# Segment softmaxes of a graph network: seam loads ahead of the row loads, all subtractions on VectorE

## Chip, core and metric

One core of one Trainium2 chip runs the whole kernel in one launch. The metric is the device time of a run in microseconds (us), as the median of several runs.

## What is computed

Two graph layers over 6,250 nodes of 128 features and 206,250 edges. In each, every edge gets a few scores (8 heads in the first layer, 4 in the second), the scores are turned into softmax weights over all edges of the same segment, and the weighted edge values are summed per node. The part that the change touches is the softmax:

```python
seg_max = jax.ops.segment_max(scores, src, num_segments=n)
exps = jnp.exp(scores - seg_max[src])
denom = jax.ops.segment_sum(exps, src, num_segments=n)
a = exps / denom[src]
...
m = jax.ops.segment_max(alpha, seg, num_segments=S)
alpha_exp = jnp.exp(alpha - m[seg])
denom = jax.ops.segment_sum(alpha_exp, seg, num_segments=S)
w = alpha_exp / denom[seg]
```

In the first softmax a segment is a source node; in the second, a pair of edge type and destination node.

## The kernel before

The edges are sorted by segment and lie in DRAM tables, padded to 212,480 rows. Each large stage is a block of its own, with a barrier of all engines behind it, so a stage that ends earlier lets everything behind it start earlier. The two softmaxes are two calls of `segment_softmax`, the first (8 heads, rows of 16 floats, table `scores`) between the edge scores and the first weighted sums, the second (4 heads, rows of 8 floats out of `by_dst`, results to `alphas`) between the scatter by destination and the second weighted sums.

Inside `segment_softmax` each of the 128 partitions holds a run of 1,660 consecutive rows, all columns, in `data`; column h is a strided view with a step of 16 or 8 floats. A segment can cross from one partition to the next, so the two "seams" are needed: `seg_before`, the segment number of the last row of the partition before, and `seg_behind`, that of the first row of the partition behind, 127 single numbers each, fetched by two DMAs of SyncE's queue. VectorE fills both with -1 first (`filled`).

The order is written out by hand, engine by engine:

- **Opening.** SyncE issues the rows in four parts (L1095), in the second softmax then `heads_of` (L1100, after GpSimd has placed all its entries, L1432), then the two seams (L1102, L1104). VectorE compares neighbours part by part (L1180), waits for the seams (L1182, L1183), makes masks (L1184 to L1187), and in the second softmax waits for `heads_of` and begins at L1205. In the first softmax ScalarE's program begins with clearing `heads_of` and `by_dst` for the second layer (L1415, then a loop over L645), and it takes up the softmax only when these have landed.
- **Peaks.** Per head VectorE scans forward (L1226) and backward (L1229) into `whole_seg[h % 2]`, the maximum of the segment for every row; GpSimd subtracts it from column h in place (L1119, `shifted`), and ScalarE takes the exponential (L1145).
- **Partial sums.** VectorE turns `link` and both masks into zeros and ones (L1233, L1235), marks self edges in the first softmax (L1238), and multiplies and sums twice per head (L1243); then the carries between partitions go through TensorE.
- **Logarithms.** Per head VectorE scans forward (L1249), adds one column (L1252) and scans backward (L1254) to the segment's total. ScalarE's order is: exponential of head h + 2 (L1151), logarithm of total h (L1158), then, when GpSimd has subtracted it in place (L1123, `normed`), the final exponential of head h (L1161). Logarithm and exponential each need a table load.
- SyncE stores the whole of `data` when all heads are done (L1109).

The lines that set who waits for whom:

```python
pool.wait_ge(peak_ready, h + 1)      # L1118, subtraction L1119
wait(dve, shifted, h - 1)            # before the backward scan of peaks
act.wait_ge(shifted, h + 1)          # before the exponential
pool.wait_ge(log_ready, h + 1)       # L1122, subtraction L1123
wait(dve, normed, h - 1)             # before the backward scan of totals
act.wait_ge(normed, h + 1)           # before the final exponential
```

Of the kernel before, what the change touches and what calls it, by code (L numbers as in the profile page):

```python
# [20 lines left out]
ALU = mybir.AluOpType  # L21
# [3 lines left out]
P = 128  # L25
# [45 lines left out]
def wait(engine, semaphore, value):  # L71

    if isinstance(value, int) and value <= 0:
        return
    engine.wait_ge(semaphore, value)


def gnn_kernel(nc, x, src, dst, edge_attr, edge_type, Wq, Wk, Wv, Wek, Wev, Wexp, Wout, bout, W_rel, attn, out):
# [27 lines left out]
    RUN = NPOS // P  # L106
# [22 lines left out]
    def sb(stack, shape, dtype=F32):  # L129
        names[0] += 1  # L130
        return stack.enter_context(nc.sbuf_tensor(f"sb{names[0]}", list(shape), dtype))
# [7 lines left out]
    def sem(name):  # L139
        names[0] += 1  # L140
        spent.append(nc.alloc_semaphore(f"{name}_{names[0]}"))
        return spent[-1]
# [58 lines left out]
    with ExitStack() as st:  # L201
# [9 lines left out]
        with nc.Block() as block:  # L211

            @block.sync
            def _(sp):
                sp.wait_ge(cleared, 3)
                for t, given in zip(ids, (src, dst, edge_type)):
                    for a, b in ((0, CUT), (CUT, P - 1)):
                        sp.dma_start(t[a:b, :],
                                     given[a * COLS:b * COLS].rearrange("(p c) -> p c", p=b - a)).then_inc(ids_loaded, 16)
# [141 lines left out]
    with ExitStack() as st:  # L361
# [4 lines left out]
        h = sb(st, [P, SLOTS, D])  # L366
# [673 lines left out]
    def segment_softmax(table, width, heads, seg, with_self, beside=None, heads_too=False):  # L1040
# [3 lines left out]
        in_runs = source.rearrange("(p t) c -> p t c", p=P)  # L1044
# [3 lines left out]
        with ExitStack() as st:  # L1048
            data = sb(st, [P, RUN, width])
            seg_before = sb(st, [P, 1])  # L1050
            seg_behind = sb(st, [P, 1])
# [4 lines left out]
            whole_seg = [sb(st, [P, RUN]) for _ in range(2)]  # L1056
# [13 lines left out]
            filled = sem("filled")  # L1070
            loaded = [sem(f"loaded{k}") for k in range(PARTS_IN)]
            seams_loaded = sem("seams_loaded")
# [6 lines left out]
            peak_ready = sem("peak_ready")  # L1079
            shifted = sem("shifted")  # L1080
# [5 lines left out]
            log_ready = sem("log_ready")  # L1086
            normed = sem("normed")
            weights_ready = sem("weights_ready")
            cuts = [RUN * k // PARTS_IN for k in range(PARTS_IN + 1)]
            with nc.Block() as block:  # L1090

                @block.sync
                def _(sp):
                    for k in range(PARTS_IN):
                        sp.dma_start(data[:, cuts[k]:cuts[k + 1], :], in_runs[:, cuts[k]:cuts[k + 1], :]  # L1095
                                     ).then_inc(loaded[k], 16)
                    if heads_too:
                        sp.wait_ge(heads_early, EARLY * R * 16)
                        sp.wait_ge(heads_late, (WINDOWS - EARLY) * R * 16)
                        sp.dma_start(head[:, :, :], heads_of.rearrange("(p t) h -> p t h", p=P)).then_inc(head_loaded, 16)  # L1100
                    sp.wait_ge(filled, 1)
                    sp.dma_start(seg_before[1:P, :], in_runs[0:P - 1, RUN - 1, seg:seg + 1],  # L1102
                                 allow_slow_non_contiguous=True).then_inc(seams_loaded, 16)
                    sp.dma_start(seg_behind[0:P - 1, :], in_runs[1:P, 0, seg:seg + 1],  # L1104
                                 allow_slow_non_contiguous=True).then_inc(seams_loaded, 16)
                    if with_self:
                        sp.wait_ge(self_ready, 1)
                    sp.wait_ge(weights_ready, heads)
                    sp.dma_start(flat, data[:, :, :].rearrange("p t c -> p (t c)")).then_inc(stored, 16)  # L1109
                    sp.wait_ge(stored, 16)  # L1110

                @block.gpsimd
                def _(pool):
                    if heads_too:
                        for w in range(EARLY, WINDOWS):
                            place_heads(pool, w, heads_late)
                    for h in range(heads):
                        pool.wait_ge(peak_ready, h + 1)  # L1118
                        pool.tensor_tensor(data[:, :, h], data[:, :, h], whole_seg[h % 2][:, :],  # L1119
                                           ALU.subtract).then_inc(shifted, 1)  # L1120
                    for h in range(heads):
                        pool.wait_ge(log_ready, h + 1)  # L1122
                        pool.tensor_tensor(data[:, :, h], data[:, :, h], whole_seg[h % 2][:, :],  # L1123
                                           ALU.subtract).then_inc(normed, 1)

                @block.tensor
                def _(pe):
# [37 lines left out]
                def _(dve):  # L1165
                    done = [0]

                    def then(instruction):
                        done[0] += 1
                        instruction.then_inc(step, 1)  # L1170
                        dve.wait_ge(step, done[0])

                    v = nc.vector
# [14 lines left out]
                    def carries(turn, n, start, op):  # L1188

                        v.tensor_copy(ends[:, 2, :], through[:, n, 0:1].to_broadcast([P, heads]))  # L1190
                        v.tensor_copy(ends[:, 3, :], through[:, n, 1:2].to_broadcast([P, heads])).then_inc(ends_ready, 1)
                        dve.wait_ge(ends_turned, turn + 1)
                        then(v.tensor_copy(ends_t[:, :, :], ps_ends[:, :, :]))
                        v.tensor_tensor_scan(chain[:, 0, :], ends_t[:, 2, :], ends_t[:, 0, :], start, op[0], op[1])
                        v.tensor_tensor_scan(chain[:, 1, ::-1], ends_t[:, 3, ::-1], ends_t[:, 1, ::-1], start,
                                             op[0], op[1])
                        then(v.memset(carry_t[:, :, :], start))
                        v.tensor_copy(carry_t[:, 0, 1:P], chain[:, 0, 0:P - 1])
                        v.tensor_copy(carry_t[:, 1, 0:P - 1], chain[:, 1, 1:P]).then_inc(carry_ready, 1)
                        dve.wait_ge(carry_turned, turn + 1)  # L1200
                        then(v.tensor_copy(carry[:, :, :], ps_carry[:, :, :]))
# [23 lines left out]
                    for h in range(heads):  # L1225
                        then(v.tensor_tensor_scan(scanned_f[:, :], same_f, data[:, :, h], carry[:, 0, h:h + 1],  # L1226
                                                  ALU.add, ALU.max))
                        wait(dve, shifted, h - 1)
                        v.tensor_tensor_scan(whole_seg[h % 2][:, ::-1], link[:, RUN:0:-1], scanned_f[:, ::-1],  # L1229
                                             carry[:, 1, h:h + 1], ALU.add, ALU.max).then_inc(peak_ready, 1)  # L1230
                        dve.wait_ge(peak_ready, h + 1)

                    v.tensor_scalar(link[:, :], link[:, :], 0.5 * LOW, None, ALU.is_gt)  # L1233
                    for k in range(2):
# [5 lines left out]
                    for h in range(heads):  # L1240
# [3 lines left out]
                                                        ALU.mult, ALU.mult, accum_out=ends[:, k, h:h + 1]))  # L1244
                        v.sem_inc(summed, 1)
                    carries(heads_too + 1, 1, 0.0, (ALU.mult, ALU.add))
                    for h in range(heads):
                        dve.wait_ge(exponent, heads + h + 1)
                        v.tensor_tensor_scan(scanned_f[:, :], same_f, grown[h % 2][:, :], carry[:, 0, h:h + 1],  # L1249
                                             ALU.mult, ALU.add).then_inc(scanned, 1)  # L1250
                        dve.wait_ge(scanned, h + 1)
                        then(v.tensor_tensor(onward[:, h:h + 1], scanned_f[:, RUN - 1:RUN], carry[:, 1, h:h + 1], ALU.add))  # L1252
                        wait(dve, normed, h - 1)
                        v.tensor_tensor_scan(whole_seg[h % 2][:, ::-1], link[:, RUN:0:-1], scanned_f[:, ::-1],  # L1254
                                             onward[:, h:h + 1], ALU.mult, ALU.max).then_inc(total_ready, 1)
                        dve.wait_ge(total_ready, h + 1)

    def weighted_sums(total, value_rows, weight_rows, width, heads, key, window, n, self_column=None):

# [170 lines left out]
    def place_heads(pool, w, placed):  # L1430
        for r in range(R):
            pool.indirect_dma_start(  # L1432
                heads_of[:, :], bass.IndirectOffsetOnAxis(ap=head_at[:, w * R + r:w * R + r + 1], axis=0),
                dst_score[:, w, r * H1:(r + 1) * H1], None, bounds_check=NPOS - 1,
                oob_is_err=False).then_inc(placed, 16)

    with ExitStack() as sums:
# [5 lines left out]
        with ExitStack() as st:  # L1443
# [17 lines left out]
            h = sb(st, [P, NEAR, D])  # L1461
# [330 lines left out]
```

## Time and profile before

| | |
|---|---|
| median of 3 runs | 9234.03 us (9226.04 to 9235.82) |
| profiled execution, its own time | 9237.02 us |
| its span, first to last instruction | 9234.7 us |
| busy: PE, DVE, ACT, POOL | 7541.1, 6122.6, 4250.0, 5470.5 us |
| first softmax (L1095 issued to L1109 issued) | 4863.0 to 5225.4 us |
| second softmax (the same lines) | 8240.2 to 8603.7 us |
| POOL L1119, L1123 | 12 instructions each, 5252 and 5436 ns on average |

Times are read from the start of the span. PE is TensorE, DVE VectorE, ACT ScalarE, POOL GpSimd, SP SyncE; a q behind a name is the engine's sequencer, which issues DMAs. In a timeline row the first number is the start in us, the second the duration, the last (x1, x2) how many instructions were merged, and in brackets stands how long the engine was idle before and what ended that.

### The profile page before, as it was taken

How to read it: one execution, taken by the hardware profiler on the slowest of the kernel's cores; microseconds unless marked ns; L12 is line 12 of the kernel's file. 1: busy time of each engine (PE TensorE's matmuls, PEld its weight loads, DVE VectorE, ACT ScalarE, POOL GpSimd, SP SyncE). 2: the span in 40 equal slices, each digit the busy share in tenths (PEclk: the TensorE clock that was granted, in tenths of full speed). 3: DMA queues.
4: the chain of work that ended last, by engine and by line, in shares of the span. 5: the costliest groups of instructions: out<-in, count | busy, mean ns of one | idle time of the engine just before them, and what ended most of it. 6: DMA issues, size and time to landing. Idle time of an engine off the chain costs nothing. (4 is left out here: it accounts for less than half of the span.)

```text
span 9234.7 us, 235694 instructions
## 1 busy us (share of the span) xinstructions
PE 7541.1 (82%) x63857; PEld 6752.2 (73%) x63858; DVE 6122.6 (66%) x11420; ACT 4250.0 (46%) x13592; POOL 5470.5 (59%) x5734
## 2 busy tenths in 40 slices
PE   6999999999979999999990188988888888830598
PEld 4669999999968888888880177687777777730477
DVE  9989989998965555555547699743333333316899
ACT  0127777777753333333330699622222222210798
POOL 1127777777777777777771222467777777772000
PEclk8889999999989999999995599899999999975799
DMA  6853333333338888888884277322222222254688
GB/s 184 253 147 102 101 103 105 105 104 105 105 105 216 219 220 218 219 219 219 219 198 113 108 230 229 96 52 58 58 58 58 58 58 58 58 47 28 172 225 211
DMA packets 2007469, 1256.88 MB, mean 136 GB/s; under 512 B 915094, under 2 KB 1812971, under 8 KB 2006352
## 3 DMA queue, kind: packets, MB, share of 16 engines
q1 hardware_dynamic: 1323810, 560.82, 24.3%
q0 software_dynamic: 218688, 558.73, 19.7%
q10 hardware_dynamic: 464878, 136.17, 6.5%
q8 instruction: 48, 0.79, 0.0%
q14 instruction: 45, 0.37, 0.0%
HBM read 751.42 MB, written 507.05 MB: 136 GB/s over the span
## 5 line engine op out<-in xcount | busy, mean ns | idle before, releaser
L1666 POOL DMA_INDIRECT by_dst<-sb x1660 | 1683.4, 1014 | 528.1 <-issue 505.5
L701 POOL DMA_INDIRECT by_src<-sb x1612 | 1609.2, 998 | 544.0 <-issue 460.1
L1692 PE MATMUL ps<-sb 128*128 x13280 | 1601.2, 279 | 367.0 <-ACT sb L1714 366.4
L919 POOL DMA_INDIRECT sb<-kv_table,sb x1660 | 1573.9, 948 | 522.4 <-issue 458.6
L1692 PEld LDWEIGHTS ps<-sb 128*128 128x128 f32 x13280 | 1526.1, 190 | 456.2 <-issue 456.2
L1403 PE MATMUL ps<-sb 128*128 128x128 f32 x7488 | 1085.3, 288 | 340.9 <-DVE sb L1377 195.4
L1403 PEld LDWEIGHTS ps<-sb 128*128 128x128 f32 x7488 | 909.9, 192 | 516.1 <-DVE sb L1377 419.3
L796 PE MATMUL ps<-sb 128*128 128x49 f32 (+1 forms) x6448 | 1265.1, 311 | 0.0
L980 DVE TENSOR_TENSOR sb<-sb,ps 128x1024 f32<-128x1024 f32 x415 | 506.7, 1221 | 1005.4 <-DMA sb<-kv_table,sb 995.3
L796 PEld LDWEIGHTS ps<-sb 128*128 128x128 f32 x6448 | 1023.6, 201 | 8.6 <-issue 1.8
L1727 DVE TENSOR_SCALAR sb<-sb 128x512 f32<-128x512 f32 x1660 | 695.3, 482 | 432.7 <-ACT sb L1706 353.9
L1010 PE MATMUL ps<-sb 128*128 128x256 f32 x3320 | 817.6, 389 | 120.0 <-DVE sb L980 113.9
L726 ACT ACTIVATE sb<-ps 128x245 f32<-128x245 f32 x1612 | 599.1, 372 | 517.2 <-PE ps L780 468.9
L1709 ACT ACTIVATE sb<-sb 128x16 f32<-128x16 f32 x415 | 90.3, 218 | 1543.1 <-DMA by_dst<-sb 1543.1
L1010 PEld LDWEIGHTS ps<-sb 128*128 128x128 f32 x3320 | 599.6, 190 | 260.4 <-issue 188.2
L799 PE MATMUL ps<-sb 128*128 128x49 bf16 (+1 forms) x3224 | 699.6, 217 | 0.0
L1733 DVE TENSOR_SCALAR sb<-sb 128x4 f32<-128x4 f32 x415 | 70.5, 170 | 883.2 <-DMA by_dst<-sb 883.2
L780 PE MATMUL ps<-sb 128*128 128x49 bf16 (+1 forms) x3224 | 634.6, 285 | 18.7 <-issue 15.9
L1377 DVE TENSOR_TENSOR sb<-sb 128x512 f32<-128x512 f32 x936 | 642.9, 687 | 0.0
L1334 ACT ACTIVATE sb<-sb 128x128 f32<-128x128 f32 x1872 | 634.7, 386 | 0.0
L947 ACT ACTIVATE sb<-ps 128x512 f32<-128x512 f32 x415 | 247.8, 597 | 803.5 <-PE ps L1025 801.3
L741 ACT ACTIVATE sb<-sb 128x196 f32<-128x196 f32 x1612 | 571.7, 361 | 0.6 <-DVE sb L834 0.6
(236 smaller groups left out, 15399.6 us busy)
## 6 DMA issues: line engine op xcount, KB each, us to landing
sb<-values SPq DMA_DIRECT2D x468, 256.0 KB, 2.8
sb<-by_dst SPq DMA_DIRECT2D x468, 256.0 KB, 3.4
by_src<-sb POOLq DMA_DIRECT2D x83, 1360.0 KB, 17.4
sb<-by_src SPq DMA_DIRECT2D x415, 272.0 KB
values<-sb ACTq DMA_DIRECT2D x415, 256.0 KB
sb<-in_edge_attr SPq DMA_DIRECT2D x381, 256.0 KB
sb<-kv_table,sb POOLq DMA_INDIRECT x1660
by_dst<-sb POOLq DMA_INDIRECT x1660
```

The source lines that it names most:

```text
L701: pool.indirect_dma_start(by_src[:, :], bass.IndirectOffsetOnAxis(ap=index[:, slot, j:j + 1], axis=0), rows[:, slot, j, :], None, bounds_c ...
L780: last = nc.tensor.matmul(ps_table[:, keys_of[n]], hot[:, slot, :, n * TILES + j], hot_hi[:, slot, keys_of[n], j], start=False, stop=True, ...
L796: nc.tensor.matmul(found_of(slot, n, j), hot_t[:, slot % BANKS, n, j, :], table[:, slot % BANKS, j, keys_of[n]], start=True, stop=False, s ...
L799: last = nc.tensor.matmul(found_of(slot, n, j), same[:, slot % 2, n, j, :], ones_bf[:, 0:width], start=False, stop=True, skip_group_check= ...
L919: pool.indirect_dma_start(kv[:, slot, j, :], None, kv_table[:, :], bass.IndirectOffsetOnAxis(ap=target[:, slot, j:j + 1], axis=0)).then_in ...
L1010: last = nc.tensor.matmul(ps_kv[:, j, :], edge_t[:, slot % BANKS, j * P:(j + 1) * P], w_e[:, :, :].rearrange("p a d -> p (a d)"), start=Tr ...
L1334: last = a.activation(distance[:, slot % BANKS, j, :], count1[:, :], ACT.Abs, bias=minus_key[:, slot % BANKS, j:j + 1])
L1377: v.tensor_tensor(by_head, by_head, columns(slot)[:, :, 0:heads].unsqueeze(3) .to_broadcast([P, TILES, heads, D // heads]), ALU.mult).then ...
L1403: last = nc.tensor.matmul(ps_sum[slot % BANKS][:, 0:D], pick[:, slot % PICKS, j, :], value[:, slot, j, :], start=(j == 0), stop=(j == TILE ...
L1666: pool.indirect_dma_start(by_dst[:, :], bass.IndirectOffsetOnAxis(ap=index[:, slot, j:j + 1], axis=0), rows[:, slot, j, :], None, bounds_c ...
L1692: last = nc.tensor.matmul(ps_feat[slot % 2][:, j, 0:FEAT], pick[:, slot % 2, t, j * P:(j + 1) * P], features[:, bass.ds(w[j], 1), t, :].re ...
L1727: last = v.tensor_scalar(pick[:, slot % 2, t, :], sources[:, slot % BANKS, :], row1[:, t:t + 1], None, ALU.is_equal)
```

## The change

Both seam loads are issued before the four parts of the rows, behind the wait for `filled`. The 24 subtractions leave GpSimd's program; VectorE does them: that of the peaks right behind the backward scan of the same head, that of the logarithms one head late (`divide(h - 1)` behind the scans of head h), the last one behind the loop. GpSimd's program holds nothing for the first softmax, and only the placing of `heads_of` for the second.

```diff
--- before.py
+++ after.py
@@ -1091,6 +1091,11 @@
 
                 @block.sync
                 def _(sp):
+                    sp.wait_ge(filled, 1)
+                    sp.dma_start(seg_before[1:P, :], in_runs[0:P - 1, RUN - 1, seg:seg + 1],
+                                 allow_slow_non_contiguous=True).then_inc(seams_loaded, 16)
+                    sp.dma_start(seg_behind[0:P - 1, :], in_runs[1:P, 0, seg:seg + 1],
+                                 allow_slow_non_contiguous=True).then_inc(seams_loaded, 16)
                     for k in range(PARTS_IN):
                         sp.dma_start(data[:, cuts[k]:cuts[k + 1], :], in_runs[:, cuts[k]:cuts[k + 1], :]
                                      ).then_inc(loaded[k], 16)
@@ -1098,30 +1103,17 @@
                         sp.wait_ge(heads_early, EARLY * R * 16)
                         sp.wait_ge(heads_late, (WINDOWS - EARLY) * R * 16)
                         sp.dma_start(head[:, :, :], heads_of.rearrange("(p t) h -> p t h", p=P)).then_inc(head_loaded, 16)
-                    sp.wait_ge(filled, 1)
-                    sp.dma_start(seg_before[1:P, :], in_runs[0:P - 1, RUN - 1, seg:seg + 1],
-                                 allow_slow_non_contiguous=True).then_inc(seams_loaded, 16)
-                    sp.dma_start(seg_behind[0:P - 1, :], in_runs[1:P, 0, seg:seg + 1],
-                                 allow_slow_non_contiguous=True).then_inc(seams_loaded, 16)
                     if with_self:
                         sp.wait_ge(self_ready, 1)
                     sp.wait_ge(weights_ready, heads)
                     sp.dma_start(flat, data[:, :, :].rearrange("p t c -> p (t c)")).then_inc(stored, 16)
                     sp.wait_ge(stored, 16)
 
-                @block.gpsimd
-                def _(pool):
-                    if heads_too:
+                if heads_too:
+                    @block.gpsimd
+                    def _(pool):
                         for w in range(EARLY, WINDOWS):
                             place_heads(pool, w, heads_late)
-                    for h in range(heads):
-                        pool.wait_ge(peak_ready, h + 1)
-                        pool.tensor_tensor(data[:, :, h], data[:, :, h], whole_seg[h % 2][:, :],
-                                           ALU.subtract).then_inc(shifted, 1)
-                    for h in range(heads):
-                        pool.wait_ge(log_ready, h + 1)
-                        pool.tensor_tensor(data[:, :, h], data[:, :, h], whole_seg[h % 2][:, :],
-                                           ALU.subtract).then_inc(normed, 1)
 
                 @block.tensor
                 def _(pe):
@@ -1229,6 +1221,8 @@
                         v.tensor_tensor_scan(whole_seg[h % 2][:, ::-1], link[:, RUN:0:-1], scanned_f[:, ::-1],
                                              carry[:, 1, h:h + 1], ALU.add, ALU.max).then_inc(peak_ready, 1)
                         dve.wait_ge(peak_ready, h + 1)
+                        v.tensor_tensor(data[:, :, h], data[:, :, h], whole_seg[h % 2][:, :],
+                                        ALU.subtract).then_inc(shifted, 1)
 
                     v.tensor_scalar(link[:, :], link[:, :], 0.5 * LOW, None, ALU.is_gt)
                     for k in range(2):
@@ -1244,6 +1238,12 @@
                                                         ALU.mult, ALU.mult, accum_out=ends[:, k, h:h + 1]))
                         v.sem_inc(summed, 1)
                     carries(heads_too + 1, 1, 0.0, (ALU.mult, ALU.add))
+
+                    def divide(h):
+                        dve.wait_ge(log_ready, h + 1)
+                        v.tensor_tensor(data[:, :, h], data[:, :, h], whole_seg[h % 2][:, :],
+                                        ALU.subtract).then_inc(normed, 1)
+
                     for h in range(heads):
                         dve.wait_ge(exponent, heads + h + 1)
                         v.tensor_tensor_scan(scanned_f[:, :], same_f, grown[h % 2][:, :], carry[:, 0, h:h + 1],
@@ -1254,6 +1254,9 @@
                         v.tensor_tensor_scan(whole_seg[h % 2][:, ::-1], link[:, RUN:0:-1], scanned_f[:, ::-1],
                                              onward[:, h:h + 1], ALU.mult, ALU.max).then_inc(total_ready, 1)
                         dve.wait_ge(total_ready, h + 1)
+                        if h >= 1:
+                            divide(h - 1)
+                    divide(heads - 1)
 
     def weighted_sums(total, value_rows, weight_rows, width, heads, key, window, n, self_column=None):
```

SyncE's queue in the second softmax, before (the rows, `heads_of`, the two seams, the store):

```order
L1095 DMA sb<-by_dst 128x415x8 x4
L1100 DMA sb<-heads_of 128x6640
L1102 DMA sb<-by_dst 127x1
L1104 DMA sb<-by_dst 127x1
L1109 DMA alphas<-sb 128x13280
```

and now:

```order
L1095 DMA sb<-by_dst 127x1
L1097 DMA sb<-by_dst 127x1
L1100 DMA sb<-by_dst 128x415x8 x4
L1105 DMA sb<-heads_of 128x6640
L1109 DMA alphas<-sb 128x13280
```

The seams went from behind the rows and `heads_of` to the front; the order of the rest is kept.

VectorE at the start of the logarithms of the first softmax, before (a scan prints as SCALAR_TENSOR_TENSOR; sb214 is `data`, sb217 `link`, sb220 `scanned_f`, sb221 and sb222 the two `whole_seg`, sb223 and sb224 the two `grown`, sb230 `carry`, sb231 `onward`):

```order
L1249 SCALAR_TENSOR_TENSOR sb220<-sb217,sb230,sb223 128x1660
L1252 TENSOR_TENSOR sb231<-sb220,sb230 128x1
L1254 SCALAR_TENSOR_TENSOR sb221<-sb217,sb231,sb220 128x1660
L1249 SCALAR_TENSOR_TENSOR sb220<-sb217,sb230,sb224 128x1660
L1252 TENSOR_TENSOR sb231<-sb220,sb230 128x1
L1254 SCALAR_TENSOR_TENSOR sb222<-sb217,sb231,sb220 128x1660
L1249 SCALAR_TENSOR_TENSOR sb220<-sb217,sb230,sb223 128x1660
L1252 TENSOR_TENSOR sb231<-sb220,sb230 128x1
L1254 SCALAR_TENSOR_TENSOR sb221<-sb217,sb231,sb220 128x1660
```

and now:

```order
L1249 SCALAR_TENSOR_TENSOR sb220<-sb217,sb230,sb223 128x1660
L1252 TENSOR_TENSOR sb231<-sb220,sb230 128x1
L1254 SCALAR_TENSOR_TENSOR sb221<-sb217,sb231,sb220 128x1660
L1249 SCALAR_TENSOR_TENSOR sb220<-sb217,sb230,sb224 128x1660
L1252 TENSOR_TENSOR sb231<-sb220,sb230 128x1
L1254 SCALAR_TENSOR_TENSOR sb222<-sb217,sb231,sb220 128x1660
L1244 TENSOR_TENSOR sb214<-sb214,sb221 128x1660
L1249 SCALAR_TENSOR_TENSOR sb220<-sb217,sb230,sb223 128x1660
L1252 TENSOR_TENSOR sb231<-sb220,sb230 128x1
L1254 SCALAR_TENSOR_TENSOR sb221<-sb217,sb231,sb220 128x1660
```

Behind the scans of head 1 stands the subtraction of head 0, which reads `whole_seg` 0, then the scans of head 2, which write it again.

## Rows read from the trace of the kernel before

**Rows 1.** Head of the page.

```profile
span 9234.7 us, 235694 instructions
```

**Rows 2.** Timeline, opening of the first softmax.

```profile
4862.99 2.20 SPq L1095 DMA_DIRECT2D sb<-scores  x4
...
4865.59 32.16 SPq L1104 DMA_DIRECT2D sb<-scores  x1
...
4898.00 0.85 DVE L1180 TENSOR_TENSOR sb<-sb 128x415 f32<-128x415 f32 x1 [7.27 <-DMA sb<-scores]
...
4914.16 0.16 DVE L1182 TENSOR_TENSOR sb<-sb 128x1 f32<-128x1 f32 x1 [15.31 <-DMA sb<-scores]
```

**Rows 3.** Timeline, ScalarE, clearing and first exponentials of the first softmax.

```profile
4864.86 203.79 ACTq L645 DMA_DIRECT2D by_dst<-sb  x102
...
5070.17 5.96 ACT L1145 ACTIVATE sb<-sb 128x1660 f32<-128x1660 f32 x2
```

**Rows 4.** Timeline, VectorE, peaks and masks of the first softmax.

```profile
4974.61 3.67 DVE L1226 TENSOR_TENSOR_SCAN sb<-sb 128x1660 f32<-128x1660 f32 x1
...
4993.57 8.07 DVE L1226 TENSOR_TENSOR_SCAN sb<-sb 128x1660 f32<-128x1660 f32 x1
...
5064.52 1.03 DVE L1233 TENSOR_SCALAR sb<-sb 128x1661 f32<-128x1661 f32 x1
...
5065.46 6.33 DVE L1235 TENSOR_SCALAR sb<-sb 128x1660 f32<-128x1660 f32 x2
...
5071.82 3.07 DVE L1238 TENSOR_TENSOR sb<-sb 128x1660 f32<-128x1660 f32 x1
...
5074.70 1.98 DVE L1243 SCALAR_TENSOR_TENSOR sb<-sb 128x1660 f32<-128x1660 f32 x1
```

**Rows 5.** Timeline, GpSimd, one subtraction among the peaks.

```profile
4993.61 4.55 POOL L1119 TENSOR_TENSOR sb<-sb 128x1660 f32<-128x1660 f32 x1 [3.56 <-DVE sb L1229]
```

**Rows 6.** Timeline, ScalarE, final exponentials of the first softmax.

```profile
5186.03 3.19 ACT L1161 ACTIVATE sb<-sb 128x1660 f32<-128x1660 f32 x1 [3.98 <-POOL sb L1123]
...
5211.06 3.34 ACT L1161 ACTIVATE sb<-sb 128x1660 f32<-128x1660 f32 x1 [3.39 <-POOL sb L1123]
...
5221.96 3.33 ACT L1161 ACTIVATE sb<-sb 128x1660 f32<-128x1660 f32 x1 [3.37 <-POOL sb L1123]
```

**Rows 7.** Timeline, GpSimd, subtractions among the logarithms.

```profile
5195.08 5.17 POOL L1123 TENSOR_TENSOR sb<-sb 128x1660 f32<-128x1660 f32 x1 [9.08 <-ACT sb L1158]
...
5217.37 4.56 POOL L1123 TENSOR_TENSOR sb<-sb 128x1660 f32<-128x1660 f32 x1 [6.34 <-ACT sb L1158]
```

**Rows 8.** Timeline, VectorE, first scan and column add of the logarithms.

```profile
5110.71 3.68 DVE L1249 TENSOR_TENSOR_SCAN sb<-sb 128x1660 f32<-128x1660 f32 x1
...
5114.42 0.16 DVE L1252 TENSOR_TENSOR sb<-sb 128x1 f32<-128x1 f32 x1
```

**Rows 9.** Timeline, VectorE, opening of the second softmax.

```profile
8367.74 0.90 DVE L1180 TENSOR_TENSOR sb<-sb 128x415 f32<-128x415 f32 x1 [30.69 <-DMA sb<-by_dst]
...
8382.13 0.16 DVE L1182 TENSOR_TENSOR sb<-sb 128x1 f32<-128x1 f32 x1 [13.49 <-DMA sb<-by_dst]
...
8389.39 0.06 DVE L1205 MEMSET sb<- 128x4 f32 x1
```

**Rows 10.** Timeline, SyncE, and issues of the stretch 8200 to 8640.

```profile
8369.77 0.34 SPq L1100 DMA_DIRECT2D sb<-heads_of  x1
...
sb<-heads_of SPq DMA_DIRECT2D x1, 3320.0 KB, 10.6
```

**Rows 11.** Timeline, VectorE, peaks, masks, logarithms of the second softmax.

```profile
8477.23 3.68 DVE L1226 TENSOR_TENSOR_SCAN sb<-sb 128x1660 f32<-128x1660 f32 x1
...
8520.61 6.26 DVE L1235 TENSOR_SCALAR sb<-sb 128x1660 f32<-128x1660 f32 x2
...
8546.92 3.68 DVE L1249 TENSOR_TENSOR_SCAN sb<-sb 128x1660 f32<-128x1660 f32 x1
```

**Rows 12.** Timeline, ScalarE, last exponential of the second softmax.

```profile
8600.54 3.17 ACT L1161 ACTIVATE sb<-sb 128x1660 f32<-128x1660 f32 x1 [3.31 <-POOL sb L1123]
```

## The prediction

> **What bounds the kernel now.** The two softmaxes are chains in which few engines work and a barrier ends each, so what counts is what ends last inside them; the rest of the span [rows 1] should only shift. I read the timeline of each engine through both softmaxes, opening, peaks, masks, logarithms, and asked at every seam between phases which engine came last. Four things are to be seen.
>
> - Openings. In the first softmax the last part of the rows is there at 4898.00, the seams only at 4914.16: the issue of the second seam sat in SyncE's queue for 32.16 us, until the rows were through [rows 2]. In the second the rows are there at 8367.74, the seams at 8382.13, and VectorE begins with `heads_of` at 8389.39, after 7.26 us of masks [rows 9].
> - First softmax, peaks. ScalarE is held by its clearing until 4864.86 + 203.79 = 5068.65 and makes its first two exponentials from 5070.17, 2.98 us each [rows 3]. VectorE needs the first one for L1243 at 5074.70 [rows 4].
> - A scan takes 3.67 us alone and 8.07 us when a GpSimd subtraction of 4.55 us starts with it, 0.04 us behind its own start [rows 4, 5]. The excess, 4.40 us, is nearly the whole subtraction: the two do not overlap, they queue. In the masks it is the same: L1233 takes 1.03 us, the two equal L1235 behind it 6.33 and 6.26 us together [rows 4, 11], where about 2.0 would be expected.
> - In the logarithms of the first softmax ScalarE waits 3.98 and later 3.39 us per head for the subtraction [rows 6], which takes 5.17 and 4.56 us [rows 7].
>
> **Price of a subtraction on VectorE.** The nearest row is L1238, two strided inputs, a strided output, same size: 3.07 us, so 3.10 from start to start. Bounds: 1.98 us, the two-input operation without strides [rows 4], and 4.55 us, GpSimd's own time for the same work [rows 5]. I take 3.10, since what is subtracted from is a strided column in place, as in L1238. What the Trainium skill states points elsewhere: GPSIMD Engine Reference, section 3.1, has 2,293 ns for a VectorE float32 add of 2,048 elements; as an estimate by that page 1,660 elements take 1.86 us. By it the sum below would be about 20 us larger. The trace does not bear it out for strided columns.
>
> **First softmax, opening.** The seams go first. What two seams cost in front of the rows: without other traffic, in the second softmax, they landed 8382.13 - (8369.77 + 10.6) = 1.8 us behind `heads_of` [rows 9, 10]; beside the clearing they took 4914.16 - (4865.59 + 32.16) = 16.4 us [rows 2]. I take 1.8 plus about 0.8 us of two more issues and the wait for `filled`, 2.6 us, because the queue is empty at that moment and the clearing only starting. Then the last part is compared at 4900.6 and VectorE goes on at 4901.5, 12.7 us earlier than now.
>
> **First softmax, peaks and masks.** Per head two scans of 3.71 (start to start) and one subtraction of 3.13: 10.55 us, eight heads 84.4, where now 5064.52 - 4974.61 = 89.9 pass [rows 4]. Masks 1.03 + 2.0, L1238 3.07. VectorE would arrive at L1243 at 4974.61 - 12.7 + 84.4 + 6.1 = 5052.4. But ScalarE's first exponential is there at 5070.17 + 2.98 = 5073.15. So of some 22 us gained here only 5074.70 - 5073.15 = 1.5 us counts: **the wait for the clearing is what comes next**, and it covers everything before it, the early seams included. The clearing may end later by as much as the rows do (0 to 2.6 us); I take 1.0, and keep **0.5 us**.
>
> **First softmax, logarithms.** Now from 5110.71 to 5221.96 + 3.33 = 5225.29, 114.6 us [rows 6, 8]. New order: two heads of scans before the first subtraction ends, 2 x (3.71 + 0.19 + 3.71) + 3.1 = 18.3. Then per head the loop goes final exponential, exponential of three heads on, table load, logarithm, subtraction. From an exponential's start to the subtraction's that is 5195.08 - 5186.03 = 9.05 us [rows 6, 7], and 3.15 for VectorE's part: 12.2. VectorE's own round, 7.6 for scans and 3.1, is 10.8, shorter. This holds for five heads. For the next no exponential of a later head is left and VectorE's 10.8 decides; for the last it is 5217.37 - 5211.06 = 6.31 plus 3.15, 9.5. With the last exponential 3.3: 18.3 + 61.0 + 10.8 + 9.5 + 3.3 = 102.9. Gain **11.7 us**. The first subtraction ends later than now (scans stand before it); the shorter rounds give more than that back.
>
> **Second softmax, opening.** Rows 2.6 us later: the last comparison from 8370.3, the masks done by 8371.2 + 7.3 = 8378.5. `heads_of` lands at 8369.77 + 10.6 = 8380.4 [rows 10] and is what VectorE now waits for: L1205 at about 8380.5 instead of 8389.39, gain 8.9, at least 6.3 if `heads_of` too lands 2.6 later behind the rows in the same queue. GpSimd's placing of the heads, which its issue waits for, is not touched. I take **8.5 us**.
>
> **Second softmax, the rest.** Peaks: four heads and L1233 take 8520.61 - 8477.23 = 43.4 us now [rows 11] and 4 x 10.55 + 1.0 = 43.2 with the subtractions in VectorE's line: each costs 3.1 and frees the next scan of 4.4, but the last excess fell on the masks and the first head had none. Masks: 6.26 becomes 2.0. Together **4.4 us**. Logarithms: 8546.92 to 8600.54 + 3.17, 56.8 us [rows 11, 12], become 18.3 + 12.2 + 10.8 + 9.5 + 3.2 = 54.0: **2.8 us**, less than half per head of the first, since only one round of four has the later exponential in it.
>
> **Sum.** 0.5 + 11.7 + 8.5 + 4.4 + 2.8 = 27.9 us. The profiled execution's 9237.0 us becomes 9209.1; the median of the runs lies 3.0 us below it, so **9206 us**, 0.30% less. About 0.2%, 18.5 us, is what a measurement of this kernel can tell from no change; that line lies at 9215.5.
>
> **Rivals.**
>
> - *The scans stay long (slower).* Perhaps a scan takes 8.07 us for another reason than GpSimd, such as reading what was just written. Then each subtraction is simply added to VectorE. First softmax: 25 us more in the peaks, less 12.7 of the opening: +12.3. Logarithms: VectorE's round is 15.1, 18.3 + 4.4 + 7 x 15.1 + 3.3 = 131.7, +17.1. Second: -8.5, +12.5, masks the same, logarithms 71.2 for 56.8, +14.4. Sum +48, 9282 us. Between this and my forecast lies 76 us for 4.4 us of excess, so it decides the sign once more than about 1.6 us of the excess stays. Against it: the scan before the first subtraction has its 3.67, and the excess fits the subtraction [rows 4, 5]. The Trainium skill, SBUF — State Buffer, section Who interferes with whom, speaks against it too: a VectorE instruction with two SBUF inputs and a GpSimd one that reads SBUF exclude each other, whoever starts first; by that rule, the trace agrees with 8.07 against 3.67 us. Chance 0.05.
> - *The early seams hold up the rows.* If they take their 16.4 us in front of the rows of the second softmax, these end at 8384.1, `heads_of` lands at 8394.7, and VectorE starts 5.3 us later than now instead of 8.5 earlier: 13.8 us of the gain gone, in the first softmax nothing, as 5052.4 + 13.8 is still before 5073. 9220 us, no change that can be told. For it: both seams are 127 single numbers. The Trainium skill, DMA: Bandwidth & Descriptors, section on why a DMA increments its semaphore by 16, says that 127 partitions put a whole DMA on one engine; no row here shows an engine by itself. Against it: 1.8 us when nothing else runs. With other small losses of the gain, chance 0.13.
> - *The subtraction costs what an unstrided one does*, the lower bound of 1.98 us. That is 1.1 us less at each of the 8 + 4 rounds of the logarithms and the 4 peaks of the second softmax; those of the first are covered. 18 us more, 9188. For it: the strides of L1238 are on three operands, here on two. Chance 0.03. The page named with the price states this case.
>
> **How the numbers follow.** My forecast has 0.79, its own range is 9197 to 9215: the clearing (2.6), the opening (2.2), a few tenths per round either way, and some microseconds by which medians differ (the runs before spread over 9.8 us). A small part of it, 0.03, ends above 9215.5. Range: 9190 to 9221, which takes in the forecast and most of the second rival. Faster 0.76 + 0.03 = 0.79; within 0.2% 0.03 + 0.13 = 0.16; slower 0.05.
>
> **What would show it.** Right: all scans at 3.7 us, L1235's successor near 1.0 each, subtractions near 3.1; VectorE idle for about 20 us before the first partial sum of the first softmax; there, ScalarE's rounds of 12.2; in the second, VectorE idle for about 2 us waiting for `heads_of`; no instruction of GpSimd between the placing and the next stage. Wrong: scans still at 8, rows of the second softmax later by more than 5 us, a subtraction far from 3.1, or the stages behind the softmaxes longer by what these gain.

## The result, and the profile after

The changed kernel takes 9210.76 us (median; 9206.59 to 9212.74), the kernel before in the same runs 9232.32 us. The ratio is 0.9975, with a 95% interval of 0.9967 to 0.9984: 0.25% faster, 21.6 us by the medians. The profiled execution took 9209.86 us.

```profile
span 9207.3 us, 235694 instructions
```

The timelines of the first softmax (the issue of ScalarE's clearing, the rows, VectorE, the end of the clearing, the store), beside [rows 2]:

```profile
4858.25 0.63 ACTq L1418 DMA_DIRECT2D heads_of<-sb  x1
4858.31 0.06 DVE L1166 MEMSET sb<- 128x1 f32 x1 [10.32 <-PEq L147]
...
4859.34 5.26 SPq L1100 DMA_DIRECT2D sb<-scores  x4
...
4885.57 0.85 DVE L1172 TENSOR_TENSOR sb<-sb 128x414 f32<-128x414 f32 x1 [27.16 <-DMA sb<-scores]
...
4910.21 0.85 DVE L1172 TENSOR_TENSOR sb<-sb 128x415 f32<-128x415 f32 x1 [7.78 <-DMA sb<-scores]
4910.98 0.15 DVE L1174 TENSOR_TENSOR sb<-sb 128x1 f32<-128x1 f32 x1
...
5067.19 1.28 ACT L1137 ACT_TABLE_LOAD   x1 [214.47 <-issue]
...
5209.38 0.40 SPq L1109 DMA_DIRECT2D scores<-sb  x1
```

The stage begins with the fill at 4858.31. The last rows are there 51.9 us later; before it was 34.9. The seams no longer cost a wait, but the rows have become as late as the seams were. The whole delay lies ahead of the first of the four parts, for which VectorE now waits 27.16 us; before it was 10.37:

```profile
4873.53 0.85 DVE L1180 TENSOR_TENSOR sb<-sb 128x414 f32<-128x414 f32 x1 [10.37 <-DMA sb<-scores]
```

The other three parts follow at steps of 8 to 9 us in both.

VectorE at the end of the peaks of the first softmax, beside [rows 4]:

```profile
5047.09 3.68 DVE L1221 TENSOR_TENSOR_SCAN sb<-sb 128x1660 f32<-128x1660 f32 x1
5050.80 2.94 DVE L1224 TENSOR_TENSOR sb<-sb 128x1660 f32<-128x1660 f32 x1
5053.65 1.01 DVE L1227 TENSOR_SCALAR sb<-sb 128x1661 f32<-128x1661 f32 x1
5054.58 1.94 DVE L1229 TENSOR_SCALAR sb<-sb 128x1660 f32<-128x1660 f32 x2
...
5071.50 1.89 DVE L1237 SCALAR_TENSOR_TENSOR sb<-sb 128x1660 f32<-128x1660 f32 x1 [12.01 <-ACT sb L1137]
```

The two masks take 1.94 instead of 6.33 us, the subtraction 2.94, and then VectorE waits 12.01 us for ScalarE, which is held by the clearing. All four kinds of scan of the peaks and the logarithms, by the groups of costliest instructions (behind the first bar stand the busy us of all twelve and the mean ns of one):

```profile
L1249 DVE TENSOR_TENSOR_SCAN sb<-sb 128x1660 f32<-128x1660 f32 x12 | 44.2, 3679 | 0.1
L1254 DVE TENSOR_TENSOR_SCAN sb<-sb 128x1660 f32<-128x1660 f32 x12 | 44.1, 3676 | 0.4
L1221 DVE TENSOR_TENSOR_SCAN sb<-sb 128x1660 f32<-128x1660 f32 x12 | 44.1, 3675 | 0.4
L1218 DVE TENSOR_TENSOR_SCAN sb<-sb 128x1660 f32<-128x1660 f32 x12 | 44.1, 3674 | 0.1
```

No scan of these takes longer than 3.72 us any more. A round of the logarithms on ScalarE, beside [rows 6]:

```profile
5174.22 3.15 ACT L1153 ACTIVATE sb<-sb 128x1660 f32<-128x1660 f32 x1 [1.78 <-DVE sb L1244]
...
5186.26 3.18 ACT L1153 ACTIVATE sb<-sb 128x1660 f32<-128x1660 f32 x1 [1.78 <-DVE sb L1244]
```

A round takes 12.04 us, and ScalarE waits 1.78 us in it instead of 3.98. The second softmax on VectorE, beside [rows 9]:

```profile
8229.92 0.06 DVE L1166 MEMSET sb<- 128x1 f32 x1 [68.72 <-PEq L147]
...
8358.65 0.90 DVE L1172 TENSOR_TENSOR sb<-sb 128x415 f32<-128x415 f32 x1 [30.43 <-DMA sb<-by_dst]
...
8370.27 0.06 DVE L1197 MEMSET sb<- 128x4 f32 x1 [3.50 <-DMA sb<-heads_of]
...
8576.99 0.35 SPq L1109 DMA_DIRECT2D alphas<-sb  x1
```

This stage begins at 8229.92, so `heads_of` is taken up at 140.4 us, which was 149.1 before. Where the time went, in us from the start of each stage (VectorE's first fill, 4863.07 and 8240.27 before, 4858.31 and 8229.92 after), worked out from the timelines of both kernels:

| | before | after | change |
|---|---|---|---|
| first softmax: rows there | 34.9 | 51.9 | +17.0 |
| seams taken up | 51.1 | 52.7 | +1.6 |
| ScalarE free of the clearing | 205.8 | 208.9 | +3.1 |
| first partial sum | 211.6 | 213.2 | +1.6 |
| first scan of the logarithms | 247.6 | 249.5 | +1.8 |
| store issued | 362.3 | 351.1 | **-11.2** |
| second softmax: `heads_of` taken up | 149.1 | 140.4 | -8.8 |
| first partial sum | 286.6 | 273.0 | -13.7 |
| store issued | 363.5 | 347.1 | **-16.4** |
| weighted sums between them, first to last matmul | 602.6 | 607.5 | **+4.9** |

The softmaxes give 27.6 us, the first weighted sums take 4.9 back. What remains between the spans is the start of the first softmax, at 4863.1 and 4858.3, which the change cannot move, and stretches of under 1 us.

### The profile page after: what moved, and what is told of

It is laid out like the page before. It is cut to its first block and busy times, and to the rows that moved or that the text cites. A ratio compares the mean times of both kernels' runs of the same rounds, so it can differ in the third digit from the quotient of the medians.

```text
span 9207.3 us, 235694 instructions
## 1 busy us (share of the span) xinstructions
PE 7530.8 (82%) x63857; PEld 6746.2 (73%) x63858; DVE 6110.4 (66%) x11444; ACT 4250.8 (46%) x13592; POOL 5334.4 (58%) x5710
## 5 line engine op out<-in xcount | busy, mean ns | idle before, releaser
L1354 POOL TENSOR_TENSOR sb<-sb 128x32 f32<-128x32 f32 x468 | 164.1, 368 | 855.4 <-DMA sb<-scores 855.4
```

## Experiments

Times and ratios are against the kernel before, beside them on the same chip. Its medians there were 9236.37 us (`seams_only`, `subs_only`, `seams_second`, `seams_split`), 9232.43 us (`rows_late`, `clear_waits_seams`, `clear_sp_after`, `clear_sp_before`) and 9229.02 us (`pool_two` and the three with added fills), so runs of different groups are compared by their ratios. "Rows" and so on are times from the start of the first softmax, as in the table.

**Each part alone.** `seams_only` is the kernel before with its seam loads ahead of the rows; `subs_only` is the change with the seams behind the rows and `heads_of`. The edit of the second:

```diff
-                    sp.wait_ge(filled, 1)
-                    sp.dma_start(seg_before[1:P, :], in_runs[0:P - 1, RUN - 1, seg:seg + 1],
...
                     for k in range(PARTS_IN):
...
+                    sp.wait_ge(filled, 1)
+                    sp.dma_start(seg_before[1:P, :], in_runs[0:P - 1, RUN - 1, seg:seg + 1],
...
```

> The kernel before with only the seam loads moved ahead of the rows; all subtractions stay on GpSimd. My theory: the change's opening is worth 8.8 us in the second softmax (VectorE's first step after heads_of 140.4 us after the stage begins instead of 149.1), and costs in the first: beside ScalarE's clearing the seams take about 16 us wherever they stand, so the last part of the rows comes 51.9 us after the start of the stage instead of 34.9, VectorE goes on at 52.7 instead of 51.1, and the clearing ends 3 us later. Sum about 7 us less than before, ratio 0.9992. Rival (the early seams are free in both softmaxes, and what the change's first softmax shows is chance): rows there at about 37.5, clearing not later, 9 to 10 us less, ratio 0.9990. The trace tells them apart, not the time.

Measured: 9229.26 us, ratio 0.9992 (0.9983 to 1.0001), which alone tells nothing. The trace shows more: rows at 53.1, seams taken up at 53.9, store at 367.1 (+4.8); second softmax `heads_of` at 140.7, store at 355.0 (-8.4). The early seams gain in one stage and cost in the other.

> The change without its seam part: seams behind the rows, all subtractions on VectorE. My theory: all the rest of the gain. First softmax: VectorE's first partial sum comes as soon as ScalarE's clearing and first exponential allow, 210.1 us after the start of the stage for 211.6 before (-1.5), logarithms 101.5 us for 114.6 (-13.1). Second: peaks, masks and logarithms -7.6. Sum 22 us less than before, ratio 0.9976; scans all at 3.7 us. Rival (most of the gain is the opening of the second softmax): under 12 us less, ratio above 0.9987.

Measured: 9220.86 us, 0.9983 (0.9974 to 0.9992), less than I expected. First softmax: store at 352.4 (-9.9), as the clearing let ScalarE go only at 210.4 and the first partial sum came at 214.8. Second: store at 356.7 (-6.8). All scans at 3.7. The weighted sums took 607.6 us, 5 more than before, which I had not counted.

**Are the early seams worth leaving out in the first softmax?**

> The change with the seams early in the second softmax only; in the first they stand behind the rows as before. My theory (in the first softmax the early seams hold up rows and clearing, and gain nothing): ScalarE's clearing ends about 206 us after the start of the first softmax instead of 209, the stage is 3 us shorter than in the change, 31 us less than before, ratio 0.9967. Rival (early seams gain in the first softmax too): 1 us or more longer than the change.

Measured: 9209.78 us, 0.9971 (0.9961 to 0.9982). Rows at 35.1, but the clearing ended at 210.6 and the store came at 352.6, no earlier than the change's 351.1. My expectation of 3 us fell: the end of the clearing differs even between runs that open the stage alike. With the seams behind the rows it was 205.8, 206.3 and 206.5 in the traces of the kernel before, `before_pad16` and `pool_two`, but 210.4 and 210.6 in `subs_only` and `seams_second`; in the other traces in which ScalarE clears it was 207.7 to 212.2. The clearing of `heads_of`, from issue to landing, in the kernel before and in `subs_only`:

```profile
heads_of<-sb ACTq DMA_DIRECT2D x1, 3320.0 KB, 66.4
```

```profile
heads_of<-sb ACTq DMA_DIRECT2D x1, 3320.0 KB, 71.7
```

So the difference is there about 70 us into the stage, before the first subtraction at 121 us; the subtractions themselves do not make it. What sets it stays open.

**Why are the rows late?** First idea, an assumption: the 127 numbers of a seam go one by one through one DMA engine and hold up the rows. `seams_split` loads each seam in two pieces, of 112 and 15 partitions:

```diff
-                    sp.dma_start(seg_before[1:P, :], in_runs[0:P - 1, RUN - 1, seg:seg + 1],
...
+                    for a, b in ((0, CUT), (CUT, P - 1)):
+                        sp.dma_start(seg_before[a + 1:b + 1, :], in_runs[a:b, RUN - 1, seg:seg + 1],
...
```

> The change, each seam loaded by two DMAs, of 112 and of 15 partitions, instead of one of 127. My theory (a DMA of 127 partitions goes through one DMA engine, one number at a time, and each of its numbers waits its turn beside the clearing): spread over 16 engines the seams are through in 2 to 4 us in the first softmax, the last part of the rows comes at 36 to 39 us instead of 51.9, VectorE goes on at about 38 instead of 52.7, clearing and stage end within 3 us of the change's, time the same or up to 3 us less than the change. Rival (small numbers are slow beside the clearing however they are spread): the rows still at about 52 us.

Measured: 9214.28 us, 0.9976 (0.9967 to 0.9985); rows at 53.5. The idea fell: 36 to 39 was expected. The DMA issues of this kernel (queue, KB, median us from issue to landing) show more:

```profile
sb<-scores SPq DMA_DIRECT2D x2, 0.4 KB, 3.0
sb<-scores SPq DMA_DIRECT2D x2, 0.1 KB, 17.4
```

The pieces of 112 numbers, issued first, land in 3.0 us; those of 15, issued 0.9 us later, take 17.4. That points away from the size and to the moment of the issue. In the change the clearing of `heads_of` is issued at 4858.25, and the rows at 4859.34, after it; before, the rows went first, at 4862.99, with the clearing 0.02 us behind. `rows_late` keeps the old order of rows and seams and only issues both 1.4 us later:

```diff
+                    sp.wait_ge(filled, 1)
                     for k in range(PARTS_IN):
...
+                    v.memset(scanned_f[:, :], 0.0)
                     v.memset(seg_before[:, :], -1.0)
```

> The kernel before, rows and seams in the old order, but SyncE issues the rows about 1.5 us later, behind a longer fill on VectorE, so that in the first softmax the clearing is issued first. Theory of order (formed after the run with the split seams: what is issued first goes through first, and the rows wait behind the many small pieces of the clearing): the last rows come at 50 to 55 us instead of 35 although no seam stands ahead of them. Rival (the seams in front hold up the rows): rows at 36 to 37 us. In the second softmax, without a clearing, rows 1 to 2 us later by both.

```profile
4855.56 0.62 ACTq L1417 DMA_DIRECT2D heads_of<-sb  x1
4855.97 1.44 DVE L1175 MEMSET sb<- 128x1660 f32 x1 [10.01 <-PEq L147]
...
4857.45 3.54 SPq L1096 DMA_DIRECT2D sb<-scores  x4
...
4907.38 0.85 DVE L1182 TENSOR_TENSOR sb<-sb 128x415 f32<-128x415 f32 x1 [8.32 <-DMA sb<-scores]
4920.43 0.16 DVE L1184 TENSOR_TENSOR sb<-sb 128x1 f32<-128x1 f32 x1 [12.20 <-DMA sb<-scores]
```

From VectorE's first instruction, 4855.97, the rows take 51.4 us, with no seam ahead of them. Counted from their own issue to the last part they take 49.9 us here and 50.9 in the change, where they took 35.0 in the kernel before. So about 15 of the 17 us are the price of being issued behind the clearing, not of the seams; about 1 more is the later issue itself. The DMA queues of this run from 4857 to 4869 and from 4873 to 4883 (packets, MB, and a share of time that is not used here; q1 is SyncE's queue with the rows, q10 ScalarE's with the clearing):

```profile
q10 hardware_dynamic: 3467, 1.15, 138.4%
```

```profile
q1 hardware_dynamic: 168, 4.04, 96.8%
q10 hardware_dynamic: 168, 0.06, 2.9%
```

For some 11 us after their issue no packet of the rows moves, only pieces of the clearing; then both queues move the same number of packets, 4.04 MB of rows beside 0.06 MB of the clearing. The run took 9242.78 us, in one execution; its store came at 375.7. The opposite, `clear_waits_seams`, holds the clearing back:

```diff
                     if beside:
+                        act.wait_ge(seams_loaded, 2 * 16)
                         beside(act)
```

> The change, but ScalarE begins the clearing only when both seams have landed. My theory: with nothing beside them the seams land within 3 us, the rows are issued before the clearing and come at 36 to 39 us instead of 52 to 54, VectorE goes on at 38, but the clearing starts 3 us later and ends at 209 to 214, so the time is the change's or up to 3 us more. Rival (the rows are late because small loads stand before them in the queue): rows at 50 or later.

Measured: 9210.56 us, 0.9975 (0.9965 to 0.9985). Rows at 37.1, seams taken up at 37.9, the clearing ends at 209.2 and the store comes at 351.4. VectorE goes on 15 us earlier than in the change, and the stage ends no earlier: the clearing covers all of it.

**What the cover hides.** SyncE issues the clearing, behind its loads:

```diff
+                    if beside:
+                        beside(sp)
                     if with_self:
                         sp.wait_ge(self_ready, 1)
...
-                    if beside:
-                        beside(act)
```

> The change, with the clearing of heads_of and by_dst issued by SyncE behind the loads instead of by ScalarE at the start of the first softmax. My theory (ScalarE's clearing covers everything that the change gains before the first partial sum of the first softmax, and by coming between it also delays the rows): rows there 37 us after the start of the stage instead of 52, first partial sum as soon as VectorE's own work allows, at 186 instead of 213, store at 324 instead of 351, 27 us less than the change, ratio to the kernel before 0.9946. Rival (VectorE's own work sets the time before the partial sums): no more than the 15 us of the rows, 0.9959 or above. Third possibility: SyncE's clearing ends later than the last weight and delays the store; then no gain.

> The kernel before, with the clearing issued by SyncE behind rows and seams. It tells what the change's edits are worth without the cover. My theory: rows at 35 us, seams 2 us behind them instead of 16, first partial sum at 197 us instead of 212, ratio 0.9985. Then the change's own edits, as the difference to the run beside it, bring about 40 us where they brought 27 in the traces: 11 more in the peaks and masks of the first softmax. Rival (no cover: the change's gain does not depend on the clearing): difference 27.

Measured: the change with it 9181.26 us, 0.9945 (0.9931 to 0.9959); the kernel before with it 9216.78 us, 0.9983 (0.9974 to 0.9992). In the traces the change's rows come at 36.7 and its store at 323.6, 27.4 us earlier; the other's store at 346.7, 15.6 earlier. In `clear_sp_after` VectorE no longer waits before the partial sums:

```profile
5037.60 1.95 DVE L1229 TENSOR_SCALAR sb<-sb 128x1660 f32<-128x1660 f32 x2
5039.58 2.93 DVE L1232 TENSOR_TENSOR sb<-sb 128x1660 f32<-128x1660 f32 x1
5042.43 1.88 DVE L1237 SCALAR_TENSOR_TENSOR sb<-sb 128x1660 f32<-128x1660 f32 x1
```

This beats both kernels of the case. Without the cover the change's edits shorten the two softmaxes by 346.7 - 323.6 + 364.4 - 347.3 = 40.2 us, where with it they did by 27.6. The medians of the two runs differ by 35.5 us, as the change also loses 5.1 us in the weighted sums here (608.4 against 603.3).

**Does a scan wait for GpSimd?** `pool_two` is the kernel before with each subtraction among the peaks in two halves:

```diff
-                        pool.tensor_tensor(data[:, :, h], data[:, :, h], whole_seg[h % 2][:, :],
...
+                        pool.tensor_tensor(data[:, 0:RUN // 2, h], data[:, 0:RUN // 2, h],
...
+                        pool.tensor_tensor(data[:, RUN // 2:RUN, h], data[:, RUN // 2:RUN, h],
...
```

> The kernel before, each subtraction among the peaks cut into two GpSimd instructions of 830 elements. Theory (a scan and a subtraction of GpSimd exclude each other, whoever starts first, for one instruction): the scan that starts with the first half takes 3.7 plus about 2.3, 6.0 us instead of 8.1, and the second half then waits for that scan and holds up the next one by the same. Rival (a scan is long because of what it reads, not because of GpSimd's instruction): 8.1 us and 3.7 in turn as before.

VectorE and GpSimd in it:

```profile
5000.10 5.61 DVE L1228 TENSOR_TENSOR_SCAN sb<-sb 128x1660 f32<-128x1660 f32 x1
5005.75 5.61 DVE L1231 TENSOR_TENSOR_SCAN sb<-sb 128x1660 f32<-128x1660 f32 x1
```

```profile
5002.17 5.71 POOL L1119 TENSOR_TENSOR sb<-sb 128x830 f32<-128x830 f32 x1
5007.81 5.72 POOL L1121 TENSOR_TENSOR sb<-sb 128x830 f32<-128x830 f32 x1
```

From the fourth on every scan now takes 5.61 us (6.0 was expected), its own 3.68 and 1.93 of half a subtraction, where they took 8.07 and 3.68 in turn; each half takes 5.7, its own time and a scan. They alternate, one whole instruction at a time. The peaks of the first softmax take 84.5 us, from 4983.33 to 5067.84, against 89.9 in the kernel before: twice 1.93 is 3.86 us, where a whole subtraction cost 4.40, and the last three halves fall on the masks. The run took 9241.78 us, in one execution; its first softmax began 9.5 us later than in the trace of the kernel before and its store came at 361.5, so the longer time does not come from there.

**Where the 5 us of the weighted sums come from.** That stage's own code is the same. From the first to the last matmul it takes 602.2 to 603.4 us in the five traces with the subtractions on GpSimd and no added fills, and 607.5 to 608.8 in the six with them on VectorE. `before_pad16` is the kernel before with 16 single-column fills on VectorE while it waits for the rows; `after_pad48` and `clear_sp_pad48` have 48:

```diff
                     v.memset(seg_behind[:, :], -1.0).then_inc(filled, 1)
+                    if not heads_too:
+                        for c in range(16):
+                            v.memset(scanned_f[:, c:c + 1], 0.0)
```

> The kernel before with 16 fills of a single column on VectorE at the opening of the first softmax, while it waits for the rows: they cost nothing there, and move everything behind them in VectorE's program by 16 instructions, as the change does by its subtractions. Theory of position (the weighted sums behind the first softmax take 602 to 603 us in all traces with the subtractions on GpSimd and 607 to 609 in all with them on VectorE, about 0.1 us once per turn of VectorE's loop, because that loop lies 16 instructions further on): 607 to 609 us for the weighted sums, from their first to their last matmul, though the subtractions are on GpSimd. Rival (something that the subtractions leave behind, on GpSimd or in the data's place): 602 to 603.

> The change with 48 such fills at the same place, so that the loop of the weighted sums lies 64 instructions behind its place in the kernel before. Theory of position, if what counts repeats within 64 instructions: weighted sums 602 to 604 us again, 5 us less than the change, ratio 0.9970. If it repeats at another distance: anything from 602 to 609. Rival: 607 to 609 as in the change.

> The change with the clearing issued by SyncE and the 48 fills: the two savings together. Theory: they add, 32 us less than the change, ratio 0.9940. Rival: 0.9945, as without the fills.

The matmuls of the weighted sums of the kernel before, then with 16 fills, then of the change (durations in ns, first and last start):

```profile
L1403 PE MATMUL ps<-sb x3744: 274/275/582, 5267.3 to 5869.9; 128*128 128x128 f32 x198
```

```profile
L1406 PE MATMUL ps<-sb x3744: 274/275/581, 5259.7 to 5866.0; 128*128 128x128 f32 x198
```

```profile
L1406 PE MATMUL ps<-sb x3744: 274/275/582, 5251.2 to 5858.7; 128*128 128x128 f32 x198
```

With 16 fills and the subtractions on GpSimd it takes 606.3 us, against 602.6. That points to the place in VectorE's program, and not to who subtracts, for most of the loss, but it is one trace, 3 us outside the spread of the five; `pool_two`, taken beside it on the same chip, has 602.3. It also stays 1.2 us below the change, which I had not expected. With 48 fills in the change it is 606.6 and 607.0: the loss does not go away at a shift of 64. Times: `before_pad16` 9232.14 us in one execution; `after_pad48` 9205.87, 0.9974 (0.9964 to 0.9984), no gain over the change's 0.9975; `clear_sp_pad48` 9180.87, 0.9947 (0.9934 to 0.9961), no gain over the kernel without fills. Which places are good stays open.

## Why the prediction was right, and where it was not

Forecast: 9206 us, faster, by the softmaxes alone, 27.9 us. The traces show 27.6 us in the softmaxes; the median came out at 9210.76, above the forecast and inside its range, mostly by a term that I did not have. That the softmaxes come within 0.3 us of the forecast is partly luck: the part before the logarithms of the first came out 2.3 us worse than its term, its logarithms 1.4 and the second softmax 0.7 us better.

- *Scans and subtractions exclude each other.* Right, and shown by `pool_two` apart from the change. The slower rival needed more than 1.6 us of the excess to stay; none did. The third rival, a subtraction near 1.98 us, fell: 2.94 in the first softmax and 3.15 in the second, around the 3.10 taken from L1238.
- *Opening of the first softmax, seams in front cost 2.6 us.* This step failed. The rows came 17 us later, VectorE went on 1.6 us later instead of 12.7 earlier. I took the seams' price for a matter of their queue being empty, and did not see that the wait and two issues let the clearing go first; that order costs about 15 us (`rows_late`). The second rival named the right size, 16.4 us, for the wrong stage and cause: in the second softmax, with nothing cleared beside them, the rows lost 1.3 us.
- *The clearing covers it.* Right, and it is why that failure cost nothing: `clear_waits_seams` has the 15 us back and the same time. The idle stretch was 12 us, not 20, as VectorE came later.
- *The clearing ends 1.0 us later.* It was 3.1, outside my bound of 2.6, so the term of 0.5 us gained was 1.6 lost, and the partial sums added 0.3 to the loss. The runs do not support the reason I gave: with the seams behind the rows and the rows as early as before it ended even later, at 210.4 and 210.6.
- *Logarithms of the first softmax, 11.7 us.* 13.1: the subtraction takes 2.94 instead of 3.10 in most of its rounds, which accounts for most of the 1.4 us.
- *Second softmax: 8.5, 4.4, 2.8 us.* 8.8, 4.9, 2.7. VectorE waits 3.50 us for `heads_of`, where about 2 was forecast; it is what comes last there now.
- *The rest of the span only shifts.* This failed by 4.9 us, in the weighted sums; 27.6 less 4.9 is 22.7, and the medians differ by 21.6. The cause is only in part known (`before_pad16`).

## What to carry to other kernels

When GpSimd helps VectorE with two-input operations in SBUF, compare an instruction's length with and without the other engine beside it before counting the help: here 4.55 us of work on GpSimd cost VectorE 4.40 us, and VectorE could do it in 3.0. Moving a small load ahead of a large one also moves the large one behind whatever another queue issues in that microsecond. And before working on a phase, ask what its successor waits for: 15 us of opening were worth nothing while ScalarE was held by the clearing; with the clearing on SyncE the first softmax of the changed kernel ended another 27 us earlier.

## What the runs showed of the hardware that I had not expected

- Rows issued 0.02 us ahead of a clearing of many small pieces from another queue were all there after 34.9 to 35.2 us (five traces); issued 1.1 to 2.5 us after it, they needed 51.1 to 53.5 us (five traces). The Trainium skill, DMA: Bandwidth & Descriptors, section on queues, rings and completion order, has the DMA engines take turns between queues, packet by packet. Once both queues move, the traces agree: 168 packets each from 4873 to 4883 in `rows_late`. But by turns alone the rows issued behind the clearing would have moved at once, and in that trace they did not for some 11 us; the load of 15 numbers in `seams_split`, landed only after 17.4 us, fits. What holds them was not tried.
- The loop of the weighted sums took 602.6 us, and 606.3 with 16 more instructions in VectorE's program in front of it (one trace), about 0.1 us for each of its some 50 turns.
